# Attention sum over the keys: the last key tile goes to GpSimd, and the sum stands one step later

## What was changed

GpSimd adds tile 7 as well, so that it adds seven tiles of a chunk and not six. N is four matmuls on `acc` alone, told to the planner as 1.0 us where it was 1.95. N and the R, I and D behind it are put one step later. The exponential that writes over tile 7 waits for GpSimd's add in place of N.

```diff
                     v = u * n_steps + n - 2
                     v -= 2 if v % TT == 0 else 0
-                    last = ("N", v // n_steps, v % n_steps // TT) if v % TT == TT - 1 else None
-                    old = lambda h: (("C", v // n_steps, v % n_steps), last or ("A", v // n_steps, v % n_steps, h)) if v >= 0 else ()
+                    old = lambda h: (("C", v // n_steps, v % n_steps), ("A", v // n_steps, v % n_steps, h)) if v >= 0 else ()
...
-                if 0 < kt < TT - 1:
+                if kt:
                     for h in range(GH):
                         put(n - 0.5, "POOL", 1.28, ("A", u, k, h), (("E", u, k, h),) + (
                             (("C", u, k - 1),) if kt == 1 else (("A", u, k - 1, h),)), [("pool_acc", 1)])
-            if n and n % TT == 0:
+            if n > TT and n % TT == 1:
                 c = n // TT - 1
                 g = ("N", u, c)
-                put(n, "PE", 1.95, g, tuple(("A", u, c * TT + TT - 2, h) for h in range(GH)), [("pe_m{m}", 1)], take=SIDE, group=g)
+                put(n, "PE", 1.0, g, tuple(("A", u, c * TT + TT - 1, h) for h in range(GH)), [("pe_m{m}", 1)], take=SIDE, group=g)
...
-                n = c * TT + TT - 1
                 for h in range(GH):
-                    self.of_bank(w, "act", ("S", u, n, h), ("E", u, n, h))
-                    pe.matmul(bank[m][h * DH:(h + 1) * DH, 0:QC], self.ones32[:, :], self.prob[:, (n % 2) * GH + h, :],
-                              start=True, stop=False)
-                for h in range(GH):
-                    w.wait_ge(sem["pool_acc"], plan.after("pool_acc", ("A", u, n - 1, h)))
+                    w.wait_ge(sem["pool_acc"], plan.after("pool_acc", ("A", u, c * TT + TT - 1, h)))
                     mm = pe.matmul(bank[m][h * DH:(h + 1) * DH, 0:QC], self.ones32[:, :], self.acc[:, a, h, :],
-                                   start=False, stop=True)
+                                   start=True, stop=True)
                 mm.then_inc(sem[f"pe_m{m}"], 1)
...
-                        if v % TT == TT - 1:
-                            sums = ("N", old[0], old[1] // TT)
-                            self.of_bank(w, "pe", sums, sums)
-                        else:
-                            w.wait_ge(sem["pool_acc"], plan.after("pool_acc", ("A", *old, h)))
+                        w.wait_ge(sem["pool_acc"], plan.after("pool_acc", ("A", *old, h)))
```

## What the kernel has to compute

```python
x = (x * s1 - mean) * rsqrt(var + eps)
q, k, v = heads(x @ Wq.T * q_dc), heads(x @ Wk.T * k_dc), heads(x @ Wv.T * v_dc * s2)
attn = softmax(einsum('bhqd,bhkd->bhqk', q, k) * scale)     # 8 x 16 x 1024 x 1024
out  = einsum('bhqk,bhkd->bhqd', attn, v) @ Ww.T * w_dc + skip
```

## Where the time went without the edit

| | |
|---|---|
| median of 3 runs | 6306.58 us (6300.68 to 6312.33) |
| profiled execution, its span | 6296.9 us |
| TensorE matmul busy | 5920.8 us, 94% |
| VectorE busy | 4471.5 us, 71% |
| GpSimd busy | 3216.4 us, 51% |
| ScalarE busy | 2409.9 us, 38% |
| TensorE's mean granted clock | 0.966 |

### Its profile

How to read it: one execution, slowest core, us unless ns; L and a number is a source line. 1 busy time by engine, 2 the same in 40 slices (tenths; PEclk the granted TensorE clock), 3 DMA queues, 4 the chain that set the end, 5 groups by cost and what they waited for, 6 DMA issues and landing times. The chain is left out here.

```text
span 6296.9 us, 73255 instructions
## 1 busy us (share of the span) xinstructions
PE 5920.8 (94%) x24000; PEld 2714.3 (43%) x24000; DVE 4471.5 (71%) x5676; ACT 2409.9 (38%) x4698; POOL 3216.4 (51%) x2625
## 2 busy tenths in 40 slices
PE   7999999999999999999986879999999999999998
PEld 4444444444444444444433324444443444444343
DVE  4655656556565565655535998989989998999984
ACT  2444444444444344444444324334242424334111
POOL 1776666766667666675655232525244342524213
PEclk7999999999999999999988989999999999999999
DMA  2332313323133232332214243444445353444433
GB/s 86 88 88 76 99 51 104 88 76 99 51 104 88 76 98 53 103 89 66 78 62 132 66 119 95 129 108 127 119 114 134 100 147 94 129 109 127 114 94 115
DMA packets 411565, 613.30 MB, mean 97 GB/s; under 512 B 58768, under 2 KB 189968, under 8 KB 410672
## 3 DMA queue, kind: packets, MB, share of 16 engines
q1 hardware_dynamic: 374320, 558.24, 31.9%
q10 hardware_dynamic: 36864, 50.38, 3.2%
HBM read 305.31 MB, written 201.38 MB: 80 GB/s over the span
## 5 line engine op out<-in xcount | busy, mean ns | idle before, releaser
L1125 POOL TENSOR_TENSOR acc<-acc,prob 128x512 f32<-128x512 f32 x1536 | 1906.0, 1279 | 822.0 <-PE bank L815 497.5
L1055 DVE TENSOR_REDUCE mx<-bank 128x1 f32<-128x512 f32 x2048 | 1308.2, 683 | 518.2 <-PE bank L785 510.4
L2090 DVE SCALAR_TENSOR_TENSOR g<-xps,bd,g 128x1024 f32<-128x1024 f32 x1024 | 1313.0, 1282 | 143.6 <-PE xps L1805 67.6
L1805 PE MATMUL xps<-sx,spread 128*128 128x512 f32 x2048 | 908.9, 528 | 143.8 <-DVE g L2090 129.0
L948 ACT ACTIVATE prob<-misc 128x512 f32<-128x512 f32 x1293 | 725.0, 599 | 820.6 <-PE misc L802 695.3
L785 PE MATMUL bank<-khat,qhat 96*128 96x512 f32 x2048 | 950.7, 526 | 19.4 <-DVE mx L1055 10.8
L2096 DVE TENSOR_SCALAR g<-g,lim 128x1024 f32<-128x1024 f32 x1024 | 892.4, 871 | 34.8
L1805 PEld LDWEIGHTS xps<-sx,spread 128*128 128x128 f32 x2048 | 357.7, 194 | 695.1 <-issue 369.0
L802 PE MATMUL misc<-qhat,khat 98*128 98x512 f32 x1467 | 626.0, 472 | 28.8 <-ACT prob L948 23.3
L785 PEld LDWEIGHTS bank<-khat,qhat 96*128 96x128 f32 x2048 | 374.6, 192 | 548.1 <-issue 339.4
L1819 PE MATMUL yps<-g,cexp 128*32 128x512 f32 x4096 | 583.5, 627 | 0.1
(11 more groups left out here) (221 smaller groups left out, 7192.2 us busy)
## 6 DMA issues: line engine op xcount, KB each, us to landing
sx<-scratch_xhl SPq DMA_DIRECT2D x512, 128.0 KB, 4.9
scratch_dx<-dx SPq DMA_DIRECT2D x64, 512.0 KB, 3.2
scratch_xhl<-xhi SPq DMA_DIRECT2D x64, 512.0 KB, 4.9
scratch_xhl<-xn SPq DMA_DIRECT2D x64, 512.0 KB, 5.2
scratch_y<-ysb SPq DMA_DIRECT2D x512, 64.0 KB
dx_t<-scratch_dx SPq DMA_DIRECT2D x59, 512.0 KB, 6.1
y_t<-scratch_y SPq DMA_DIRECT2D x59, 512.0 KB, 3.8
xt_n<-in_x SPq DMA_DIRECT2D x112, 256.0 KB, 3.0
```

The lines of the kernel that those rows point to most:

```text
L1055: dve.tensor_reduce(self.mx2[:, h * TT + qt, c:c + 1], bank[m][:, 0:QC], AX.X, ALU.max).then_inc(sem[f"dve_m{m}"], 1)
L1125: pool.tensor_tensor(self.acc[:, a, h, :], self.acc[:, a, h, :], self.prob[:, (n % 2) * GH + h, :], ALU.add).then_inc(sem["pool_acc"], 1)
L1805: mm = pe.matmul(self.xps[t % 2][:, half * BANK:(half + 1) * BANK], self.spread[:, 2 * part + half, :], self.sx[:, n % 2, wd, :], start=Tr ...
L2090: dve.scalar_tensor_tensor(self.g[:, t % 4, :], self.xps[t % 2][:, :], self.bd[:, i % 2, tl:tl + 1], self.g[:, (t - 1) % 4, :], ALU.mult, ...
```

## Measured

The kernel now needs 1.5% more time.

The changed kernel takes 6396.31 us (6391.09 to 6400.76) beside 6305.3 us of the kernel before: a ratio of 1.0149, 95% interval 1.0136 to 1.0162, so 91 us slower where 56 us faster were forecast. The profiled execution spans 6390.3 us. The attention part alone is longer: 3190.5 us from its first exponential to its last add, before 3095.8. What lies behind it, the scan, has the same length in both within 3 us.

What follows compares the result with a forecast made beforehand. TensorE was taken as the bound in full flow, GpSimd in the last unit. 6306.6 - 74 (fewer sum matmuls) + 10 (waits) + 6 (last unit) = about 6249 us, range 6226 to 6288.

Steps and rivals of the forecast that it cites:

- GpSimd's load as 67% going to 77%: Attention in full flow: four more adds per chunk, 5.1 us of about 49 us, leave GpSimd's load under TensorE's.
- its way to the slower side: Steps with a GpSimd side multiply: backlog delays exponentials and scores, 2 us in each of 64 chunks, about 6360; chance 0.06.
- 10 us were allowed: Attention chunks: exponentials wait for the add two steps before; 10 us added for waits that now reach TensorE.
- The later place of the sum keeps its distance to the adds, a step: Sum put one step later: still a step from the adds, with slack for the output behind it; no cost counted.
- The saving: TensorE in all 64 chunks: four sum matmuls fewer, 1.16 us each chunk, about 74 us, nearly all off the time.
- The adds take 1.28 us: GpSimd in each chunk: four added adds of 1.28 us, 5.1 us.
- the gap between the chunks: Last unit, GpSimd-bound: four more adds mostly fit the gap, but are exposed behind the last exponential; about 6 us in all.

## Looking back

### Why the prediction was wrong

**The main cause.** The 256 adds moved to GpSimd cost 104 us: the changed kernel is 91 us slower than before, and the same kernel without them 13 us faster. Of these, 49 us are shown to be GpSimd's time: with the added adds cut to 64 of 512 columns and every engine's order kept, the kernel fell by that much, and the one chunk in eight where GpSimd was already full fell by 46 us over seven batches. The other 55 us stay open. Then there is a later sum, which costs 38 us more, and the halved sum, which gives back 51: -51 + 38 + 104 = +91. These three are steps along one path, each with an order that the planner worked out anew. The change in the first chunks alone cost 71 us and in the second chunks alone 56, together more than 91, so another path would divide the loss otherwise.

**The bound was named for the average and not for the stretch.** The prediction took GpSimd's load as 67% going to 77%, "under TensorE's". In the second chunk of every batch's third unit GpSimd already worked 46.3 of 48.2 us, as 12 side multiplies stand there. Eight adds more (10.2 us) made it 56.5 of 58.8: +10.6 us, seven times, 74 us. With eight of the multiplies cut to 64 columns and nothing else changed, the chunk fell to 52.6 us and the kernel by 42 us. That and the 49 us of the short adds are two ways of relieving the same chunk, and do not add up. The prediction did tell of this path, as its way to the slower side, with a chance of 6%, and spread over all chunks: 10 us were allowed where the adds cost 104.

**"The later place of the sum keeps its distance to the adds, a step" failed.** In the planner's list a second chunk's pieces stand ahead of the next unit's, so the sum can follow the last product at once, and the next unit's first scores follow the sum. At the end of a third unit TensorE's four sums took 4.91 us, where a clean one holds it for 0.97: three of them waited for adds, and the clock was at its lower level (0.50). Over seven batches the four sums took 3.9 us from the first start to the last end at the end of a first unit, 4.7 us at that of a third, and 1.07 us at the two others, where an undisturbed sum takes 1.04. With eight side multiplies cut short the 4.7 us became 1.3, so what the sum waits for at the end of a third unit is GpSimd's backlog. Without the added adds it took 4.3 us there, and 3.6 at its old step, so neither the added adds nor the later place is needed for this wait. With the second chunk's sum planned inside the next unit, the kernel lost 35 us and not 91. How much of these 56 us is the wait at the unit ends, and how much the order that the planner then finds, was not separated.

**The later place had a price that no row of busy time told.** Once in a batch VectorE makes a tiny product on 8 columns with two operands, for the normalisation of the next batch, beside GpSimd's adds. Before, it got through at the end of the next add (0.63 or 1.23 us). In the changed kernel it meets the row of adds at another moment and took 4.6 us in five of seven batches. VectorE's maxima for the next unit stood behind it, and TensorE waited 4.0 us and then ran partly at the lower clock. With that product replaced by a one-operand instruction the changed kernel fell by 39 us. In the kernels without the added adds the later place cost 38 us, and the long product was there in six of seven batches, at the old step in one.

**The saving was mis-sized.** The 1.16 us for four matmuls is busy time, which runs to the end of the last one, while the next four have already started. From the first start of the four to the start of the next four it is 0.86 to 0.88 us in 63 of the 64 chunks of the kernel before, 56 us in all. The halved sum alone measured 51 us, 0.80 per chunk, where 74 were forecast.

**What held.** The adds take 1.28 us, and GpSimd's average load came out as reckoned (379 of 500 us). In the last unit the gap between the chunks took up added adds: its first chunk kept its 29.0 us, and its second, to the last add, went from 37.3 to 43.6 us, where 6 us in all were forecast.

**What stays open.** Adds cut to 64 columns in the changed kernel's order give back 49 of the 104 us. The other 55 lie in what the short adds still take (1.15 us for four) and in the order planned around long ones; which part is which was not tried. By place, the kernel with short adds is above the one planned without them by 7.1 us in each second unit, by 0.2 in each third, and by 9 us in the last batch as a whole.

### What to carry to other kernels

Ask for the load of the engine that gets more work in every repeated stretch, not over the whole: an engine at 67% on average was full in one chunk of eight, and that chunk took nearly all of the added work as time. When a piece is moved "one step later" in a fixed order, look at what stands behind it at the ends of the loop, and at which instructions of other engines it now runs beside. Size a saving by one clean occurrence, from its start to the start of the next instruction.

### What the runs showed of the hardware

A VectorE scalar_tensor_tensor on 128x8 values, both operands in SBUF, took 0.17 us with GpSimd idle. Beside back-to-back 128x512 adds of GpSimd it ended some 20 to 30 ns after the end of an add: at times of the first that ended (0.43 to 1.24 us), at times of the fourth (4.59 to 4.62 us, once 4.91), once of the sixth (6.27 us, in the kernel without the added adds and with the sum at its old step). In every one of the 34 long cases, over seven kernels, that add was the last of its row, and GpSimd's next instruction began 2.1 to 2.6 us later; in the short ones the row went on. A one-operand reciprocal of the same size took 0.19 to 0.20 us beside the same adds. One operand is not enough, though: a one-operand tensor_scalar on 128x8 took 0.65 us beside the adds in the changed kernel, ending with an add, and 0.16 us in the kernel before, where GpSimd was idle. The Trainium skill, "SBUF — State Buffer", section "SBUF: two separate sides", says that such a VectorE instruction and a GpSimd instruction that reads SBUF share a port pair as an exclusive lock for a whole instruction, and the loser blocks. The traces agree on the blocking; here, in the 4.59 us of the changed kernel, it lasted over the ends of three adds and ended with the fourth, not with the first. Why it passed at the first end in some batches and only at the end of the row in others stays open.

Matmuls on 32 columns each, which overlap when all operands are there (four of them in 0.97 us), took 4.91 us when three of them waited for their own add at the lower clock (0.50), and the trace counted all of it as busy. At the full clock such a sum with waits took 3.9 to 4.5 us, in the kernel without the added adds.
